# A softplus's last steps moved ahead of the last multiply of a chunk, in a four-layer sequence kernel

### Which function is being tuned?

```python
# layer 2 (branches fwd and inv)
xV = einsum('btd,kdr->btkr', Q, V);  cum_yW = cumsum(einsum('btd,kdr->btkr', K, W), axis=1)
h = gelu(Q @ router_w1.T + router_b1);  weights = softmax(h @ router_w2.T + router_b2 + expert_bias)
out = einsum('btkr,kdr->btd', xV * cum_yW * weights[..., None], U) + weights @ b
x = layernorm(x + (fwd + alpha_bi * inv) @ W_O.T)
# layer 3
dt = softplus(x @ W_dt.T + b_dt + dt_bias)
A_bar = exp(dt[..., None] * A)      # then the scan over the tokens
```

### What was edited?

The two last VectorE operations of the softplus, each on 128x1024 f32, are taken out of `means`, where they stood between the additions of the two halves of `o_ps` in the chunk that follows (or after the last chunk). The first of them now closes `correction`, in group 5, and the second (which also waits for ScalarE's logarithm) stands at the end of group 6, in chunks 1 to 7. There are seven pairs before and after. Their operands and results are the same. In the code, `correction` is called at g == 5 after `weigh` of (2, 3), and `softplus` at g == 6 after `weigh` of (4, 5).

```diff
                 for n in range(2):
-                    if n == 1 and c > 1:
-                        softplus(c - 1)
                     eng.wait_ge(o_ready, TPC * (c - 1) + 2 * n + 2)
...
                 nc.vector.tensor_tensor(corr, expn, corr, ALU.subtract).then_inc(corr_ready, 1)
-
-            def softplus(c):
-                corr = corr_at(c)
                 eng.wait_ge(corr_ready, c)
                 step(nc.vector.scalar_tensor_tensor(out=corr, in0=tokens(c - 1), scalar=0.0, in1=corr, op0=ALU.max, op1=ALU.add))
+
+            def softplus(c):
                 eng.wait_ge(log_ready, c)
                 nc.vector.tensor_tensor(tokens(c - 1), corr_at(c), expn_at(c), ALU.add).then_inc(dt_ready, 1)
                 eng.wait_ge(dt_ready, c)
...
                     if g == 5 and not first:
                         correction(c)
+                    if g == 6 and not first:
+                        softplus(c)
```

### What did one profiled run look like?

The page is one execution under the profiler, slowest core; times in us unless marked ns, Lnnn a source line. Parts: engine busy times, 40 slices in busy tenths (PEclk is TensorE's granted clock), DMA queues, the critical chain, the costliest instruction groups (busy, mean ns, idle before and its releaser), DMA issues. The chain is left out here.

```text
span 2781.5 us, 43868 instructions
## 1 busy us (share of the span) xinstructions
PE 2556.0 (92%) x15059; PEld 1576.8 (57%) x15059; DVE 1957.6 (70%) x4039; ACT 1387.1 (50%) x2469; POOL 1103.4 (40%) x1090
## 2 busy tenths in 40 slices
PE   7999999999999999989999998899999999977983
PEld 4433333333333333347777776688888888855762
DVE  3766666667666666435666754999999999975246
ACT  2455555555555555644455444655555555543310
POOL 2522222222222221110001000799898989854443
PEclk9999999999999999999999999999999999987997
DMA  8633332233223220110000000000000000023775
GB/s 238 169 60 58 58 64 56 55 63 63 56 55 55 55 55 29 64 51 16 16 31 16 16 8 20 12 11 11 11 11 11 11 11 11 8 82 128 246 226 174
DMA packets 109601, 166.41 MB, mean 60 GB/s; under 512 B 15876, under 2 KB 74296, under 8 KB 106232
## 3 DMA queue, kind: packets, MB, share of 16 engines
q1 hardware_dynamic: 99064, 143.24, 20.4%
q0 software_dynamic: 6144, 16.79, 1.9%
q10 hardware_dynamic: 4224, 4.19, 0.4%
HBM read 97.66 MB, written 62.01 MB: 57 GB/s over the span
## 5 line engine op out<-in xcount | busy, mean ns | idle before, releaser
L646 ACT ACTIVATE ssm_in_dt<-att_s 128x512 f32<-128x512 f32 (+3 forms) x1280 | 615.7, 535 | 459.6 <-PE att_s L543 233.3
L735 DVE TENSOR_REDUCE att_partmax<-att_s 128x1 f32<-128x512 f32 x768 | 492.1, 685 | 263.0 <-PE att_s L529 219.1
L517 PE MATMUL att_s<-att_ks,att_qs 49*128 49x512 f32 (+3 forms) x1280 | 491.6, 442 | 46.4 <-DVE att_partmax L735 39.2
L543 PE MATMUL att_s<-att_qs,att_ks 49*128 49x512 f32 (+3 forms) x1280 | 466.0, 430 | 9.0 <-ACT ssm_in_dt L646 6.8
L1790 POOL TENSOR_TENSOR ssm_cc<-ssm_cc,ssm_h 128x512 f32<-128x512 f32 x256 | 331.5, 1295 | 239.8 <-DVE ssm_h L1847 237.2
L543 PEld LDWEIGHTS att_s<-att_qs,att_ks 49*128 49x128 f32 x1280 | 213.9, 186 | 374.4 <-ACT ssm_in_dt L646 271.2
L434 POOL TENSOR_SCALAR_AFFINE_SELECT ssm_in_dt<-ssm_in_dt 128x256 f32<-128x256 f32 x256 | 104.0, 406 | 785.5 <-ACT ssm_in_dt L646 773.5
L586 PE MATMUL att_o_ps<-ssm_in_dt,att_vst 128*32 128x512 f32 (+3 forms) x2560 | 348.0, 552 | 3.6 <-ACT ssm_in_dt L646 3.6
L1805 POOL TENSOR_TENSOR ssm_out_z<-ssm_out_z,ssm_cc 128x512 f32<-128x512 f32 x256 | 334.7, 1307 | 0.1
L1730 ACT ACTIVATE ssm_cc<-ssm_c_ps,ssm_cur 128x512 f32<-128x512 f32 x256 | 198.9, 777 | 224.4 <-PE ssm_c_ps L1679 224.4
L517 PEld LDWEIGHTS att_s<-att_ks,att_qs 49*128 49x128 f32 x1280 | 213.5, 186 | 123.7 <-DVE att_partmax L735 99.1
(11 more groups left out here) (323 smaller groups left out, 4185.2 us busy)
## 6 DMA issues: line engine op xcount, KB each, us to landing
qk_halves<-ssm_in_dt SPq DMA_DIRECT2D x64, 256.0 KB
moe_sorted<-att_hidden SPq DMA_DIRECT2D x31, 512.0 KB, 9.3
moe_rows<-moe_sorted SPq DMA_DIRECT2D x62, 256.0 KB
moe_answers<-moe_mixed SPq DMA_DIRECT2D x62, 256.0 KB
att_far<-bias_tables SPq DMA_DIRECT2D x96, 136.0 KB, 8.8
att_stage_q<-qk_halves SPq DMA_DIRECT2D x96, 128.0 KB, 4.4
att_stage_k<-qk_halves SPq DMA_DIRECT2D x96, 128.0 KB, 5.9
ssm_raw<-in_w_bc SPq DMA_DIRECT2D x30, 256.0 KB, 2.6
```

The costliest lines, as they stand in the source:

```text
L517: mm = nc.tensor.matmul(s1[:, S1_BANK[at], 0:hi - lo], qs[p % 3][half(b, ROWS), I * P:(I + 1) * P], ks[p % 3][half(b, ROWS), lo:hi], start ...
L543: mm = nc.tensor.matmul(s2[:, turn % RING, 0:hi - lo], ks[p % 3][half(b, ROWS), J * P:(J + 1) * P], qs[p % 3][half(b, ROWS), lo:hi], start ...
L646: nc.scalar.activation(prob[:, b, step % 2, x * CH + lo:(x + 1) * CH], s2[:, turn % RING, 0:CH - lo], ACT.Exp, scale=1.0 / HD).then_inc(s2 ...
L735: nc.vector.tensor_reduce(most, piece, AX, ALU.max).then_inc(s1_read, 1)
```

### How long did it take before?

| | us |
|---|---|
| device time, median of 3 (range) | 2783.18 (2777.01 to 2785.61) |
| the profiled execution: time, span | 2783.18, 2781.5 |
| busy over the span: TensorE, VectorE, ScalarE | 2556.0, 1957.6, 1387.1 |
| the stage of the chunks, 1500 to 1600 us, of 100 us: TensorE, VectorE, ScalarE | 97.59, 72.42, 51.53 |
| granted TensorE clock, 1500 to 1600 us | 1.00 |
| in the chunk that ends near 1544 us: the logarithm on ScalarE, start and duration | 1528.11, 1.15 |

### Did it help?

Run time went up by 0.55%.

| | before | after |
|---|---|---|
| device time, median of 14 (range), us | 2783.03 (2773.42 to 2785.61) | 2795.92 (2788.14 to 2808.00) |
| ratio, 95% interval | | 1.0055 (1.0042 to 1.0067) |
| the profiled execution: span, us | 2781.5 | 2792.0 |
| third output tile of chunk 0 to third output tile of chunk 7, us | 394.66 | 406.00 |
| chunk period, us | 57.26 | 58.64, one of 60.29 |

The change makes the kernel slower by 0.55%, which is 15.3 us (11.7 to 18.6) by the means of the executions, 2781.9 and 2797.2 us; by the medians it is 12.9 us. The profiled execution took 2793.68 us. Its stage of the chunks (from the start of the third output tile of chunk 0 to that of chunk 7) is 11.3 us longer, its span 10.5 us.

A forecast was written before the change was run, and what follows sets the result against it. The prediction took TensorE, at the full granted clock, plus its few waits to bound the kernel. Only the first operation's longer wait counted: 7 chunks x 1.35 us = 9.4 us, giving 2792.5 us, range 2786 to 2798.

The forecast's parts named there:

- Where the operations stood nothing waits for them: Between the halves of the output sums VectorE idled 2.87 us afterwards, so taking the operations out gives nothing back.
- TensorE's wait grows by about 1.35 us, and everything behind it moves along: Before group 6's multiply, the first operation (1.22 us) lengthens TensorE's 0.54 us wait, delaying all that follows: 9.4 us over 7 chunks.
- the way I named for a smaller loss: Later TensorE waits inside a chunk shrink, giving most of 9.4 us back: about 2784 us; chance of same 0.32.
- The second operation is covered by idle time and 0.3 us of slack: Before group 7's multiply, its 1.23 us fills 0.94 us idle; the multiply comes 0.25 us later, which slack should just cover.
- A chunk costs what TensorE computes plus its few waits: In the chunk stage TensorE is busy 97.59 of 100 us at full clock; VectorE matters only where TensorE waits.

### Why was the prediction wrong?

The forecast was a wait of TensorE longer by 1.35 us in each of seven chunks, 9.4 us in all, and 2792.5 us (2786 to 2798). The direction was right and the kernel is slower, but by 15.3 us (11.7 to 18.6): the forecast lies below that interval, and 2783.0 + 15.3 = 2798.3 us is just over the range, though the median of 2795.92 is inside.

**Main cause of the slowdown.** The first of the two moved operations (1.22 us) stands ahead of VectorE's multiply of group 6, for whose PSUM bank TensorE already waited. That wait grew from 0.54 to 1.92 us per chunk, and the time from one chunk to the next by 1.38 us: 1.38 x 7 = 9.7 us. Behind some of these waits TensorE's granted clock falls from 1.00 to 0.50, which is from 2.4 to 1.2 GHz (two small products take 1.08 us instead of 0.61), and each fall costs about 1.65 us more. The profile of the changed kernel has one such fall, so it shows 9.7 + 1.65 = 11.3 us. With the first operation moved alone the kernel took 2796.23 us, with the time between chunks at the same 58.64 us as with the full change; with both operations put behind the last multiply and weighing of the chunk it took 2782.75 us, ratio 0.9993 (0.9971 to 1.0016).

**"Where the operations stood nothing waits for them": right.** Taken out of there and put behind group 7, the stage of the eight chunks took 394.72 us against 394.66 before.

**"TensorE's wait grows by about 1.35 us, and everything behind it moves along": right.** The waits for this multiply sum to 13.1 us against 3.5 us, and the time between chunks without a fall of the clock rose by 1.38 us. Nothing was given back later, which was the way I named for a smaller loss.

**"The second operation is covered by idle time and 0.3 us of slack": right.** With or without it the time between chunks is 58.64 us, and the first output tile takes 3.57 us where the clock held. In such a chunk the multiply of group 7 starts 1475.93 - 1475.34 = 0.59 us behind the start of that tile, against 1530.89 - 1530.52 = 0.37 us before: 0.22 us later, where 0.25 was forecast.

**"A chunk costs what TensorE computes plus its few waits": here it failed.** The sum took the duration of the products from rows at a granted clock of 1.00 and let a wait cost only its own length. A wait that becomes 1.92 us can also make the work behind it slower. The profile of the full change shows one such fall in seven chunks (60.29 us to the next chunk), that of the first operation alone three in seven (60.23, 60.32, 60.32). With both operations at the end of group 6 there are two shorter waits, 0.55 us and one that costs 1.0 us, and no fall: stage +7.0 us, ratio 1.0024 (1.0004 to 1.0045).

That the idle time is what lowers the clock was tested by making it longer and then filling it. With one more operation of the same size the wait is 3.2 us and the clock falls in seven chunks of seven, stage +31.2 us, 2806.44 us. With eleven additional, unused products of TensorE in that wait only 0.6 us stays idle; there is no fall, the stage is +18.6 us and the time 2797.03 us, although VectorE does the same and TensorE more. Six such products in the change's own wait gave +9.7 us in the stage, again without a fall.

Waits of 1.91 to 1.93 us occur 12 times in the profiles of the full change and of the first operation alone, and 4 of them were followed by a fall; the two in the last chunk, of 1.58 and 1.59 us, were not. The Trainium skill, in "TensorE: Matmul & The Clock Gate", section "What's actually happening", has it that what the clock gate looks at runs freely and is not reset when a kernel starts. That would fit that equal waits had different outcomes; no run here shows it. Its section "HAM oscillation — how this bites in real kernels" tells of a loop whose cold clock is paid again after every wait; the kernel with the 3.2 us wait agrees, with a fall in each of seven chunks.

What stays open is the rest: 15.3 - 11.3 = 4.0 us (0.4 to 7.3) is not located. It may be more falls in ordinary executions than in the profiled one, but the granted clocks of the executions do not speak for many. Their mean was 0.9635 in 31 executions after the change and 0.9639 in 35 of the kernel before. One minus the clock, times the time, is an estimate of what the lower level costs in an execution, if TensorE works throughout it: 102.2 against 100.6 us on average, a difference of 1.6 us, about one fall, uncertain by almost 4 us. For the first operation alone it is 100.3 us. A part may be the kernel before itself, whose 14 executions beside the result have a mean of 2781.9 us and the 35 beside the experiments one of 2784.8. It varies up to 2797.43 us, and the kernel with six filling products shows that part of the spread arises ahead of this stage: its profiled execution reached the first output tile 14.2 us later than that of the kernel before.

### What carries over to other kernels?

Before a piece of work is put between others on an engine that has time to spare, look for the next instruction of it that the bound engine waits for: a wait shown there, even 0.54 us, meant here that all of the added work was paid. A place behind the last such instruction was free here. And where an added wait is longer than those the kernel already has at the full clock, add the chance that the matmuls behind it run at half the clock, and look at the granted clock behind the waits in the profile.

### What did the runs show of the hardware that was not expected?

- Waits of 1.91 to 1.93 us between dense matmuls were followed by TensorE's lower level in 4 of 12 cases, and waits of 2.85 to 3.19 us at the same place in 7 of 7; waits of 0.5 to 0.6 us there never were, in the profiles here. Each fall cost 1.59 to 1.68 us behind the waits of 1.92 us, and once 2.81 us behind a wait of 3.19 us.
- Behind the wait of 1.92 us shown above the matmuls ran 1.3 us at a granted clock of 1.00 before it fell to 0.50; behind the wait of 3.19 us the first one was slow already (0.80 us instead of 0.50).
- Additional matmuls that only fill such a wait made the kernel with the wait of 3.2 us faster, by 12.5 us in the stage.
- Where a matmul waits for its stationary side, the idle time on TensorE's row (0.56 us) is less than what the wait costs (1.0 us per tile).
